# A gated cross-attention kernel: unrolled loop, one-piece sums, and halves of x and exponentials in turn

**Profiler page.** One profiled execution on the slowest core, in us unless ns is written; L12 is line 12 of the kernel. 1 busy time (PEld: TensorE's weight loads), 2 busy tenths in 40 slices (PEclk: granted clock), 3 DMA queues, 4 the chain that ended last, 5 costly groups with the idle time before them and its releaser, 6 DMA issues.

```text
span 202.1 us, 4194 instructions
## 1 busy us (share of the span) xinstructions
PE 182.8 (90%) x1330; PEld 127.6 (63%) x1330; DVE 168.4 (83%) x397; ACT 128.4 (64%) x262; POOL 143.4 (71%) x182
## 2 busy tenths in 40 slices
PE   5999899948799999979999799999798999988990
PEld 2778579636586677647766666768683544434880
DVE  0058899989799999969995999999958789988982
ACT  3129729468655868377847859689434799993900
POOL 4015804995899469989899878799930857785794
PEclk9999999999999999999999999999999999999997
DMA  5999970039988949996695889495681000000057
GB/s 133 311 360 389 327 230 5 2 65 183 153 167 167 178 85 201 230 191 120 117 150 149 207 169 212 89 134 102 130 243 59 3 0 3 0 0 2 5 192 221
DMA packets 65827, 28.71 MB, mean 142 GB/s; under 512 B 56177, under 2 KB 63505, under 8 KB 65809
## 3 DMA queue, kind: packets, MB, share of 16 engines
q1 hardware_dynamic: 65077, 28.48, 61.3%
q10 hardware_dynamic: 732, 0.01, 0.2%
HBM read 8.81 MB, written 2.10 MB: 54 GB/s over the span
## 4 chain that ended last, share of the span: by engine, by line
PE 35%; POOL 22%; DVE 17%; issue 9%; ACT 8%; DMA 6%; SPq 2%; POOLq 0%; DVEq 0%; ACTq 0%
PE bank L1345 10%; POOL Ssb L587 8%; PE bank L1359 8%; POOL area L595 7%; POOL M L685 4%; DMA area<-in_L_xattn_w_kv_dram 4%; PE bank L1524 4%; PE bank L1447 3%; DMA VW<-area 2%; PE bank L1276 2%; DVE sm L963 2%; ACT area L697 2%; DVE M L1049 2%; DVE area L1198 1%; PE bank L1298 1%
## 5 line engine op out<-in xcount | busy, mean ns | idle before, releaser
L1345 PE MATMUL bank<-M,xnT 128*128 128x385 f16 (+1 forms) x288 | 52.6, 337 | 3.8 <-ACT area L697 1.7
L1359 PE MATMUL bank<-VW,PT 128*128 128x256 f16 (+3 forms) x420 | 48.2, 273 | 1.4 <-DMA PT<-area 1.4
L587 POOL TENSOR_TENSOR Ssb<-Ssb,rs 128x385 f32<-128x385 f32 (+1 forms) x46 | 39.3, 882 | 13.2 <-DVE rs L967 13.2
L1359 PEld LDWEIGHTS bank<-VW,PT 128*128 128x128 f16 (+1 forms) x420 | 40.6, 97 | 8.6 <-issue 2.2
L1345 PEld LDWEIGHTS bank<-M,xnT 128*128 128x128 f16 (+1 forms) x288 | 27.8, 98 | 25.4 <-issue 3.2
L595 POOL TENSOR_TENSOR area<-Ssb,area 128x385 f16<-128x385 f32 (+1 forms) x45 | 42.4, 971 | 0.3 <-ACT area L730 0.3
L730 ACT ACTIVATE area<-Ssb 128x385 f16<-128x385 f32 (+1 forms) x45 | 24.3, 546 | 21.5 <-POOL Ssb L587 19.9
L963 DVE TENSOR_REDUCE sm<-Ssb 128x5 f32<-128x385 f32 (+1 forms) x48 | 25.7, 572 | 5.8 <-ACT Ssb L744 5.7
L944 DVE TENSOR_REDUCE mx<-bank 128x5 f32<-128x385 f32 (+1 forms) x48 | 26.5, 574 | 1.2 <-PE bank L1345 0.6
L951 DVE TENSOR_TENSOR Ssb<-bank,mx 128x385 f32<-128x385 f32 (+1 forms) x48 | 26.3, 575 | 0.0
L744 ACT ACTIVATE Ssb<-Ssb 128x385 f32<-128x385 f32 (+1 forms) x48 | 22.8, 535 | 0.7 <-DVE Ssb L951 0.7
(11 more groups left out here) (142 smaller groups left out, 283.9 us busy)
## 6 DMA issues: line engine op xcount, KB each, us to landing
area<-blank SPq DMA_DIRECT2D x5, 512.0 KB, 3.6
x_sb<-in_x_dram SPq DMA_DIRECT2D x4, 512.0 KB, 13.2
out_dram<-M SPq DMA_DIRECT2D x6, 256.0 KB, 2.5
Ssb<-blank SPq DMA_DIRECT2D x1, 1280.0 KB, 6.9
area<-in_L_xattn_w_q_dram SPq DMA_DIRECT2D x1, 1024.0 KB, 10.9
area<-in_L_xattn_w_kv_dram SPq DMA_DIRECT2D x1, 1024.0 KB, 14.0
area<-in_L_xattn_w_out_dram SPq DMA_DIRECT2D x1, 1024.0 KB, 17.2
wdf<-in_L_ffn_w_down_dram SPq DMA_DIRECT2D x1, 704.0 KB, 5.8
```

Source lines behind the costliest of these rows:

```text
L587: pool.tensor_tensor(v, v, wide(rs, par, c), ALU.mult).then_inc(s_norm, 1)
L1345: ins = pe.matmul(banks[base + c][:, 0:HB[c] * KEYS], xnT[:, a, kd, bass.ds(i * P, P)], rhs, start=k == 0, stop=k == 3 * KD - 1)
L1359: ins = pe.matmul(banks[6 + par][:, 0:D], PT[0:n, par, a, j, :], rhs, start=a + j + m == 0, stop=a == 1 and j == JB - 1)
```

**Starting point.**

| | before |
|---|---|
| median of 3 runs | 203.25 us (202.86 to 203.76) |
| profiled execution | 203.9 us, span 202.1 us |
| PE busy | 182.8 us (90%) |
| DVE busy | 168.4 us (83%) |
| POOL busy | 143.4 us (71%) |
| ACT busy | 128.4 us (64%) |
| granted TensorE clock | 0.994 |
| chain that ended last | PE 35%, POOL 22%, DVE 17%, issue 9%, ACT 8%, DMA 6% |

**Computes.**

```python
# x (2,1024,256), ctx (2,77,256); 16 heads of 64; FF 704
def xattn(x, context):
    xn = layernorm(x) * gamma + beta                 # x is already a layernorm of the input
    q = (xn @ w_q).reshape(B, SQ, 16, 64)
    k, v = split(context @ w_kv)
    attn = softmax(einsum("bhqd,bhkd", q * SCALE, k))
    return (einsum(attn, v).reshape(B, SQ, 1024) @ w_out + b_out) * tanh(gate[0])

def ffn(x):                                          # fake quantisation to 8 bits
    xq = act_quant(x, clip_x)                        # one maximum over all of x
    h = act_quant(silu(xq @ quant(w_gate).T) * (xq @ quant(w_up).T), clip_down)
    return h @ quant(w_down).T                       # weights: one scale per row

x = x + tanh(g_xattn) * xattn(layernorm(x), ctx)
y = x + tanh(g_ffn) * ffn(layernorm(x))
```

**Patch.** The loops of VectorE and TensorE are written out. VectorE takes the sums of a tile in one instruction instead of three, the maxima of the centred rows for two tiles at a time, and the block maxima of the FFN weights for blocks 1 and 2 at tile 5 and 3 to 5 at tile 9. GpSimd makes the halves of x for a group in two parts, after two successive tiles. On ScalarE the high half of the tile before and the exponential of this tile alternate, piece by piece. In the preparation the scale of w_down and the transposes of x move, and the wait for VW of batch 1 stands ahead of its first reader.

```diff
@@ GpSimd
-            def low(g):
-                for i in range(KD):
+            def low(g, parts=range(KD)):
+                for i in parts:
...
-                if t == 5:
-                    low(2)
-                if t == 8:
-                    low(3)
+                if t in (4, 5):
+                    low(2, [t - 4])
+                if t in (7, 8):
+                    low(3, [t - 7])
@@ ScalarE
-            values(range(0, 8))
+            values(range(0, 12))
             high_half(0, 0)
-            values(range(8, 12))
             exps(1, 1)
             affine(2)
             affine(3)
...
             exps(2, 0)
             high_half(2, 0, 1)
             exps(3, 1)
-            high_half(3, 1, 1)
             act.wait_ge(s_wready, 1)
-            centred(0, 0)
...
-            with act.Fori(2, TILES // 2 - 1) as pair:
+            def halves_and_exps(i, par, half):
+                for c in range(NB3):
+                    high_half(i - 1, 1 - par, half, [c])
+                    exps(i, par, [c])
+
+            halves_and_exps(4, 0, 1)
+            centred(0, 0)
+            weight_rounds(0)
+            centred(1, 1)
+            halves_and_exps(5, 1, 2)
+            weight_integers(0)
+            centred(2, 0)
+            with act.Fori(3, TILES // 2 - 1) as pair:
                 i = act.snap(pair * 2)
                 f = act.snap(pair - 2)
-                exps(i, 0)
+                halves_and_exps(i, 0, pair - 1)
                 weight_rounds(f)
                 centred(i - 3, 1)
-                high_half(i, 0, pair)
-                exps(i + 1, 1)
+                halves_and_exps(i + 1, 1, pair)
                 weight_integers(f)
                 centred(i - 2, 0)
-                high_half(i + 1, 1, pair)
...
-            exps(TILES - 2, 0)
+            halves_and_exps(TILES - 2, 0, TILES // 2 - 2)
@@ VectorE
-            def largest(t):
...
+            def largest(t, n=1):
+                dve.wait_ge(s_xc, t + n)
+                dve.tensor_reduce(amax[:, t:t + n], xc[:, t:t + n, :], AX.X, ALU.max, apply_absolute_value=True)\
+                    .then_inc(s_am, n)
...
-            def step(i, par, f=None):
+            def step(i, par):
                 t, tp, base = i - 3, 1 - par, NB3 * par
                 front(i, par, base)
                 residual(t, tp)
-                if f is not None:
-                    block_largest(f)
+                if i in BLOCKS:
+                    block_largest(*BLOCKS[i])
                 dve.wait_ge(s_x2, t + 1)
-                sums(i, par, 0)
                 moments(t, tp)
-                if f is not None:
-                    block_scale(f)
-                sums(i, par, 1)
+                if i in BLOCKS:
+                    block_scale(*BLOCKS[i])
                 dve.wait_ge(s_bn, t + 1)
-                sums(i, par, 2)
+                if t >= 2:
+                    dve.wait_ge(s_xc, t - 1)
                 mean_var(t, tp)
-                if f is not None:
-                    block_inverse(f)
+                dve.wait_ge(s_exp, 3 * i + NB3)
+                dve.tensor_reduce(sm[:, par, :], Ssb[:, par, 0:HK].rearrange("p (h k) -> p h k", k=KEYS), AX.X, ALU.add)\
+                    .then_inc(s_sum, NB3)
+                if i in BLOCKS:
+                    block_inverse(*BLOCKS[i])
                 inverse(i, par)
-                largest(i - 4)
+                if par == 1:
+                    largest(i - 5, 2)
...
+            BLOCKS = {5: (1, 3), 9: (3, FB + 1)}
...
             front(0, 0, NB3, True)
+            dve.wait_ge(s_gate, 2)
+            dve.tensor_tensor(sc[:, 5:6], sc[:, 0:1], sc[:, 1:2], ALU.mult).then_inc(s_tgate, 1)
+            dve.tensor_scalar(sc[:, 6:8], sc[:, 3:5], 1.0, None, ALU.add).then_inc(s_tgate, 1)
+            dve.wait_ge(s_tgate, 2)
+            dve.reciprocal(sc[:, 8:10], sc[:, 6:8]).then_inc(s_tgate, 1)
             deviations(2, 4)
...
             softmax_sums(0, 0)
+            value_low_halves(range(0, 4))
+            front(1, 1, NB3, True)
+            value_low_halves(range(4, 12))
+            softmax_sums(1, 1)
+
+            front(2, 0, NB3)
 
             dve.wait_ge(s_wd, 16 * 2)
             link(dve.tensor_reduce(dmax[:, :], wdf[:, :, :], AX.X, ALU.max, apply_absolute_value=True), s_wmax)
             link(dve.tensor_scalar(dscale[:, :], dmax[:, :], 1.0 / QMAX, None, ALU.mult), s_wmax)
             dve.reciprocal(dinv[:, :], dscale[:, :]).then_inc(s_wready, 1)
-            value_low_halves(range(0, 4))
-            front(1, 1, NB3, True)
-            value_low_halves(range(4, 12))
-            softmax_sums(1, 1)
-
-            front(2, 0, NB3)
             softmax_sums(2, 0)
             front(3, 1, 0)
...
-            with dve.Fori(2, TILES // 2 - 1) as pair:
-                i = dve.snap(pair * 2)
-                f = dve.snap(pair - 1)
-                step(i, 0)
-                step(i + 1, 1, f)
+            for i in range(4, TILES - 2):
+                step(i, i % 2)
@@ TensorE
-            pe.wait_ge(s_sub, 3 * 2)
-            scores(2, 0, NB3)
             for g in (2, 3):
                 for i in range(KD):
                     transposed_x(g, i)
+            pe.wait_ge(s_sub, 3 * 2)
+            scores(2, 0, NB3)
             for n in range(J_VT, JOBS):
                 was_read(n)
             scores(3, 0, 0)
...
-            for t in (4, 5, 6, 7):
-                scores(t, 0, NB3 * (t % 2), max(t - 2, 3))
-                attend(t - 2, 0, t % 2, t // 2 - 1)
...
-            pe.wait_ge(s_xlo, 3 * KD)
-            pe.wait_ge(s_vw[1], 16 * 2 * KD)
-            with pe.Fori(4, 6) as pair:
-                both(pair)
-            pe.wait_ge(s_xlo, 4 * KD)
-            with pe.Fori(6, TILES // 2 - 1) as pair:
-                both(pair)
+            for t in range(4, TILES - 2):
+                if t % 4 == 0 and t >= 8:
+                    pe.wait_ge(s_xlo, (t // 4 + 1) * KD)
+                scores(t, t // BT, NB3 * (t % 2), max(t - 2, 3))
+                if t - 2 == BT:
+                    pe.wait_ge(s_vw[1], 16 * 2 * KD)
+                attend(t - 2, (t - 2) // BT, t % 2, t // 2 - 1)
```

More of the change, by code:

```diff
@@ L986, in mean_var, with block_largest, block_scale, block_inverse @@
                 dve.bn_aggr(mvp[:, par, :], st2[:, par, :]).then_inc(s_mv, 1)
-            def largest(t):
[L990 to L993, removed]
+            def largest(t, n=1):
+                dve.wait_ge(s_xc, t + n)
+                dve.tensor_reduce(amax[:, t:t + n], xc[:, t:t + n, :], AX.X, ALU.max, apply_absolute_value=True)\
+                    .then_inc(s_am, n)
             def variance(a, z, var):
                 dve.tensor_scalar(var_e[:, 1, a:z], var, EPS, None, ALU.add).then_inc(s_ve2, 1)
[L999 to L1010, removed]
-            def step(i, par, f=None):
+            def block_largest(a, z):
+                dve.tensor_reduce(wmax[:, a:z, :], wf[:, a:z, :, :], AX.X, ALU.max, apply_absolute_value=True)\
+                    .then_inc(s_wlarge, z - a)
+            def block_scale(a, z):
+                dve.wait_ge(s_wlarge, z)
+                dve.tensor_scalar(wscale[:, a:z, :], wmax[:, a:z, :], 1.0 / QMAX, None, ALU.mult)\
+                    .then_inc(s_wscale, z - a)
+            def block_inverse(a, z):
+                dve.wait_ge(s_wscale, z)
+                dve.reciprocal(winv[:, a:z, :], wscale[:, a:z, :]).then_inc(s_winv, z - a)
+            def step(i, par):
                 t, tp, base = i - 3, 1 - par, NB3 * par
@@ L1059, in _ @@
             softmax_sums(0, 0)
[L1061 to L1064, removed]
             value_low_halves(range(0, 4))
@@ L1070, in _ @@
             front(2, 0, NB3)
+            dve.wait_ge(s_wd, 16 * 2)
+            link(dve.tensor_reduce(dmax[:, :], wdf[:, :, :], AX.X, ALU.max, apply_absolute_value=True), s_wmax)
+            link(dve.tensor_scalar(dscale[:, :], dmax[:, :], 1.0 / QMAX, None, ALU.mult), s_wmax)
+            dve.reciprocal(dinv[:, :], dscale[:, :]).then_inc(s_wready, 1)
             softmax_sums(2, 0)
             front(3, 1, 0)
[L1073 to L1077, removed]
             softmax_sums(3, 1)
@@ L1081, in _ @@
             dve.wait_ge(s_wf, 16 * 6)
-            block_largest(0)
+            block_largest(0, 1)
             dve.wait_ge(s_x2, 1)
             moments(0, 0)
-            block_scale(0)
+            block_scale(0, 1)
             dve.wait_ge(s_bn, 1)
             mean_var(0, 0)
-            block_inverse(0)
-            with dve.Fori(2, TILES // 2 - 1) as pair:
-                i = dve.snap(pair * 2)
-                f = dve.snap(pair - 1)
-                step(i, 0)
-                step(i + 1, 1, f)
+            block_inverse(0, 1)
+            for i in range(4, TILES - 2):
+                step(i, i % 2)
             front(TILES - 2, 0, 0)
```

**After the run.** The edit saved 1.2% of the run time.

The kernel after the change takes 201.55 us (201.09 to 201.83), beside 203.5 us for the kernel before in all runs so far; the ratio is 0.9884, 95% interval 0.9834 to 0.9934. By that ratio it is 2.4 us faster (1.3 to 3.4 us), where 5.0 us were forecast; the two medians lie 2.0 us apart.

What follows compares the result with a forecast made beforehand. The prediction took TensorE to bound the attention loop at 6.42 us per tile, with VectorE nearly as full. Gains of 1.7 + 2.8 + 0.5 = 5.0 us gave 198.3 us, range 196.3 to 201.0.

Steps and rivals of the forecast that it cites:

- TensorE sets the pace: In the attention loop, scores of 3.14 us and attend of 3.28 us follow without a gap, 6.42 us per tile.
- Ahead of the loop, forecast 1.5 to 2 us: Before the loop, x's transposes put earlier and the w_down maximum off the path were to gain 1.5 to 2 us.
- The loop, forecast 2.8 us: In the loop, removing or shortening waits for VW and PT and a small one at tile 7 was to gain 2.8 us.
- The 0.5 us of issue: Before the scores of tile 8, 0.5 us of issue behind the VW wait was to go with it.
- the 1.23 us for VW: Before the scores of tile 8, the 1.23 us wait for second-batch VW, which they do not read, was to go whole.
- The 1.63 us at steps 10 and 11: In the loop, of a 1.17 us wait for PT after GpSimd made x halves in one go, 0.7 us was expected back.
- The small wait at step 7: At tile 7 in the loop, a small wait of the same kind was to go too, within the 2.8 us.
- VectorE, forecast 0.5 us at the end: At the loop's end, where VectorE is behind, the one-piece sum was to be worth about 0.5 us.
- the forecast 0.1 to 0.3: On VectorE, one sum instead of three taking 1.56 us should save 0.1 to 0.3 us per tile, hidden in the loop.
- The way to the slower side: High halves behind waiting exponentials make low halves and transposes late; 0.8 us lost on each of ten tiles gives 206 us.

**Why the forecast had the direction right and the size wrong.**

VW is the product of the values and w_out, PT holds the transposed probabilities, and an attend multiplies the two on TensorE; both tiles are filled by transposing DMAs from one queue. The time is looked at in three stretches of TensorE: ahead of the loop, the loop of ten tiles, and the end up to the turning of the last probabilities.

**Bound of the loop.** "TensorE sets the pace" held for single tiles, at 6.42 us each, but over the ten tiles TensorE lost 3.45 us beside its 64.2 us before and 2.89 us after. That GpSimd and the transposing DMAs matter only where they fall behind was true, and the transposes fell behind in four places after the change.

**Ahead of the loop, forecast 1.5 to 2 us, came as 0.16 us.** The steps named were right: the maximum over w_down and the reading of x's transposes left the path, and the scores of tile 3 began 2.2 us earlier, counted from the same mark (the products of the values behind tile 0's scores). The step that failed is one that was left out: that the first attend could follow. It needs VW, and the DMA queue held the later VW transposes behind that of tile 0's high half, which waits for GpSimd and ScalarE. In the kernel before, the last VW transpose landed about 1.6 us before TensorE needed it. In the changed kernel it was issued 0.4 us later behind the mark and took 4.4 us to land instead of 3.5, and TensorE idled 1.86 us. With that one transpose moved behind three of the VW ones, this stretch became 2.03 us shorter than in the changed kernel, and the idle time vanished.

**The loop, forecast 2.8 us, came as 0.56 us.** One term was counted twice. The 0.5 us of issue that were to go with the 1.23 us for VW lie inside that wait, as the chain of the kernel before shows:

```profile
83.34 4.94 DMA VW<-area
88.28 0.47 issue
88.75 3.32 PE bank L1345 x18
```

Start to start that wait was 1.39 us, and it went whole. In what follows a step carries the number of the tile whose scores it makes; its attend is that of two tiles before. The 1.63 us at steps 10 and 11 shrank to 0.74 us, about as forecast. The small wait at step 7, which was to go too, grew from 0.43 to 1.25 us. The missed step of the forecast is that nothing would take the place of what was removed: 2.28 us of waiting went, and 1.72 us came, 0.82 us at step 7, 0.37 us at step 8 and 0.53 us at step 13.

What the runs showed in its place: each of the waits at steps 7, 8, 10 and 13 ends on a transpose for PT that took 4.2 to 4.6 us to land, where the median is 3.6 us. At 3.6 us the last three would not be there (an estimate from issue and landing), and that at step 7 would be half as long. For step 7 an edit shows the cause: with two presets of 512 KB taken out of there, the DMA share fell from 1.19 to 0.88 and the wait by 0.66 us. For step 10 the trace shows a 16 KB packet of the kind "instruction" between issue and landing, and for steps 8 and 13 such a packet and a preset; no run tried to move those packets. The merged maxima over the FFN weights are not the cause: the wait of 0.62 us at step 10 was gone with them spread, but it was also gone in the kernel that kept them and only had its VW transposes moved.

**VectorE, forecast 0.5 us at the end, came as 0.92 us.** The mechanism was right and the size too small. The single sum takes 1.43 us, where the three took 1.56 us back to back and 1.63 us in the loop: 0.2 us a tile, within the forecast 0.1 to 0.3. VectorE took up the first tile behind the loop 1.44 us after its scores started, instead of 2.59 us, and the wait for the last probabilities fell from 1.12 to 0.2 us. The kernel before with only ScalarE's alternation has the same gain (end 13.63 us, before 14.55), and so has the changed kernel without the alternation (13.64): they don't add up, because with either only 0.2 us of waiting is left for TensorE there.

The Trainium skill, Perfetto Trace Analysis, section Optimizing Scalar/DVE Operations, says that larger operations can help where the engine is saturated, by a fixed overhead in each. The sum's 0.2 us agrees.

**The way to the slower side**, high halves late behind exponentials, is real and small: in the kernel before it cost the loop 0.42 us, not 8 us. The high halves of tiles 3 and 4 went to the DMA queue 2.7 and 1.2 us later there, where 3.2 and 1.8 us were to spare, those of tiles 5 to 8 by 0.2 to 0.9 us, and those behind them no later. The end gained more than that, and in all that variant ran at 0.992 (0.9883 to 0.9958) of the kernel before.

**The main cause.** The three stretches sum up to 1.64 us gained: 0.16, 0.56 and 0.92. The largest part is at the end, where VectorE reaches the first tile behind the loop 1.15 us sooner. The forecast of 5.0 us took waits away one by one, and what was freed was taken by the next input of the same instructions, which came by DMA: VW in the in-order queue ahead of the loop (2.03 us in that stretch, shown by the reordered queue, of which the loop, started sooner, gave 1.23 us back), and transposes that landed late in the loop (0.66 us by the presets, shown by moving them; 1.5 us at steps 8, 10 and 13 seen in the traces alone). With VW first, the maxima spread and the presets moved together, the stretches gain 2.93 us against before and not 5. GpSimd, with 0.36 us idle in 34 us, was nearly full there, but 1.31 us of the 3.20 us that TensorE lost in that loop stand at one late landing, so GpSimd is not shown to be the limit. The two profiled spans differ by 2.6 us: 1.64 us are these stretches, and 0.93 us arose before them, with the arrival of the first loads, and is not the change's.

**Open.** Whether the instruction packets delay the transposes, and whether code can be laid out so that they fall elsewhere, wasn't tried. Each stretch comes from one execution, so parts of 0.3 to 1 us in the loop that hang on when such a packet comes can't be put down to an edit. Whether GpSimd sets the pace once the landings are even wasn't tried either.

**What to carry to other kernels.**

Price a removed wait not by its length but by the slack of whatever lands next: for each wait you take away, look up when the next input of that same instruction landed. An in-order DMA queue is one engine more in that list; a transfer that waits for its data holds all behind it, and a bulk preset beside latency-bound transposes cost time in both places tried. When an input comes late, look at its issue and its landing apart before you blame the engine that made it: the same half was issued at the same distance behind the mark in two kernels and landed 1.2 us later in one, and the difference looked like the gain of an edit that had nothing to do with it.

**What the runs showed of the hardware that was not expected.**

The time from a transpose's issue to its landing goes with what else is in the DMA engines. Of the 303 transposes for PT and VW in the eight traces between 38 and 142 us, 166 had neither a preset under way beside them nor an instruction packet starting before they landed, and 161 of these took 3.3 to 3.7 us. The 40 with a 16 KB instruction packet of the queue q8 and no preset have a median of 4.4 us. The packets come at other times in kernels that differ by one line: at 100.4 us in the changed kernel, at 104.2 us with the maxima spread.

Times go with the mean granted TensorE clock of the execution. For the kernel before on one chip the two executions at 1.0 took 202.43 and 202.82 us, and the five at 0.985 to 0.987 took 204.04 to 205.46 us; on another chip the five at 0.999 or 1.0 took 203.29 to 204.24 us, and the four at 0.985 or 0.986 took 204.85 to 205.32 us. The changed kernel's four lay at 0.993 to 0.999. So part of the difference in medians may be the clock, and the stretches, cut from traces at 0.994 or more, are the safer measure. Besides, up to 1.8 us between executions arise before the first products, while the loads arrive.
